# Fewer filler matmuls at eleven places and one-column bias products in three gaps, in a four-layer decoder on eight cores

## The chip, the cores and the metric

The kernel runs on the 8 cores of one Trainium2 chip. Each core computes one of the 8 sequences of the batch, with all weights loaded into its own on-chip memory, and no core talks to another. The metric is the time of the slowest core in microseconds (us); before the change it is 396.49 us, the median of 3 runs (396.38 to 396.58).

## The reference, cut to what matters

`x` is 8 x 256 x 128. Four layers follow each other, each with three residual steps, `x = x + step(layernorm(x))`:

```python
x = x + L0_attn(ln(x))            # gated linear recurrence (hawk) and a gated MLP
x = x + L0_xattn(ln(x), ctx)      # 16 heads, "x0" in the kernel
x = x + L0_ffn(ln(x))             # 15 experts
x = x + L1_attn(ln(x))            # 16 heads, "a1"
x = x + L1_xattn(ln(x), ctx)      # 16 heads with a mask, "x1"
x = x + L1_ffn(ln(x))             # three bidders, "f1"
x = x + L2_attn(ln(x))            # differential attention
x = x + L2_xattn(ln(x), ctx)      # matrix LSTM, "x2"
x = x + L2_ffn(ln(x))             # 8 experts
x = x + L3_attn(ln(x))            # 16 heads with position offsets, "a3"
x = x + L3_xattn(ln(x), ctx)      # 2 x 16 heads, "x3"
x = x + L3_ffn(ln(x))             # tree of routers
```

The bias products belong to `L1_ffn`:

```python
xln = _ln(x, ln1_w, ln1_b)
att_out = sigmoid(xln @ Wr) * (xln @ Wv) @ Wo
rwkv_state = xln @ Ws
x = x + att_out
h = _ln(x, ln2_w, ln2_b)
hr = square(relu(h @ K_rwkv))     # 2 bidders x 512, then @ V_rwkv
out_trans = h @ W1 * sigmoid(rwkv_state @ W2) @ W3
```

The kernel scales the normed tokens by `ln1_w` and `ln2_w`, and applies the additive `ln1_b` and `ln2_b` after the product: `Wr`, `Wv`, `Ws` times `ln1_b`, and `W1` and the eight 128-column blocks of `K_rwkv` times `ln2_b`, are twelve products whose moving operand is one column. Each gives a per-partition bias.

## The kernel before, in words

A core keeps the transposed tokens X (128 features on partitions, 256 tokens in a row) on chip from start to end. Every engine has one instruction stream in program order, written out by hand, and semaphores between the streams. Nothing is planned by a tool: the order of the code is the order on each engine.

A residual step begins with a norm. TensorE centres X (`norm_centre`, L386), ScalarE squares (L389), TensorE averages the squares (`norm_variance`, L393), ScalarE takes log and exp (`norm_invert`, L397 and L399), VectorE multiplies (`norm_scale`, L404 and L406), and TensorE goes on with projections. TensorE thus waits for other engines several times in each step.

Into these waits the kernel puts fillers. `keep_warm(pe, count, bank)` (L381) issues `count` matmuls of 128x256 in bf16 on a constant; their output is read by nobody. TensorE executes them in order ahead of the instruction that has to wait: where the awaited event comes before the last filler is done, the fillers themselves hold up the work behind them.

The places that matter:

- Start: 5 fillers ahead of the first `norm_centre`, 6 ahead of the first `norm_variance`. After it come two transposes of the context (L1316, L1317; they wait for the context's DMA), four products for the gates (L1320) and 7 more fillers ahead of the first projection (L1324).
- x0: 33 fillers between `norm_variance(2)` and the wait for `keys_split`, which GpSimd's two subtractions (L456, L459) raise. Then `stack` (L468) spreads keys over partitions for the heads.
- Ends of the five attentions (x0, a1, x1, a3, x3), in `heads_on_tensor`: 3 fillers ahead of the last `turn_weighed` (L797, it waits for ScalarE's copy L896), and 8 (26 in x3) behind it, ahead of `turn_outputs` (L857, it waits for VectorE's division).
- x1: 5 fillers ahead of `stack_by_part(20)`.
- f1: behind `norm_variance(6)` the twelve bias products (4 at L1472, 8 at L1474), then 4 fillers, then the wait for `normed` and the three projections L1478 to L1480. ScalarE loads the table of sigmoid and computes L1846; VectorE computes L2148 and raises `value_gated`; behind 12 fillers TensorE waits for that with L1483. After `norm_variance(7)` there are 12 fillers. VectorE copies all twelve biases out of PSUM at L2142, behind `norm_scale` 6.
- x2: 34 fillers ahead of the two transposes L1639 and L1640, which wait for a chain of small operations of VectorE and ScalarE (the last is L2302).
- x3: 19 fillers between the output projection (L862) and the `norm_centre` that waits for VectorE's residual sum (L2382).

Of the kernel before, what the change touches and what calls it, by code (L numbers as in the profile page):

```python
# [25 lines left out]
HEADS, HD = 16, 8  # L26
# [93 lines left out]
def build(nc, dram):  # L120
    ctx = ExitStack()
    with ctx:
# [36 lines left out]
        PS = ctx.enter_context(nc.psum_tensor("banks", [128, 8, 512], F32))  # L159
# [5 lines left out]
        def W(name, lo=0, n=None):  # L165
            a, full = W_AT[name]
            return WT[:, a + lo:a + lo + (full if n is None else n)]

        def C(name, i=0, n=1):
            a, _ = C_AT[name]  # L170
            return CL[:, a + i:a + i + n]
# [12 lines left out]
        def small(lo, *shape):  # L184
            return part_of(SM, lo, shape)
# [40 lines left out]
        INNER_LOG, INNER_RSTD = arena(0, T), arena(5376, T)  # L226
        F1_BIAS = small(700, 12)
        f1_confidence = small(0, 2, 4)
# [117 lines left out]
        f1_biases_ready, f1_biases_copied = nc.alloc_semaphore("f1_biases_ready"), nc.alloc_semaphore("f1_biases_copied")  # L346
# [32 lines left out]
        def keep_warm(pe, count, bank):  # L379
            for _ in range(count):  # L380
                nc.tensor.matmul(PS[:, bank, 0:T], ONES16[:, 0:128], ONES16[:, 0:T], start=True, stop=True)  # L381
# [419 lines left out]
        def heads_on_tensor(pe, first, count, values, slot, slots, causal=False, alibi=False, masked=False):  # L801
# [45 lines left out]
            weigh_last(pe, last, range(3, 4), causal)  # L847
            keep_warm(pe, 3, 0)
            turn_weighed(pe, last, last)
            keep_warm(pe, 26 if count > HEADS else 8, 0)  # L850


        def turn_outputs(pe, tokens, groups):

            pe.wait_ge(heads_divided, groups)
            for qt in range(TT):
                last = nc.tensor.transpose(PS[:, 1, 128 * qt:128 * qt + 128], tokens[:, qt, :], K("ident"))  # L857
            last.then_inc(outputs_turned, 1)
# [319 lines left out]
        def weigh_block(dve, n):  # L1178
# [3 lines left out]
                                           op1=ALU.mult).then_inc(blocks_weighted, 1)  # L1182

        def key_bank(i):
            return PS[:, (2, 3, 1, CENTRED, VARIANCE)[i % 5], 0:T]
# [6 lines left out]
        def rectify_key(act, i):  # L1192

            act.wait_ge(keys_multiplied, i + 1)
            nc.scalar.activation(f1_key[:, i, :], key_bank(i), ACT.Relu, bias=F1_BIAS[:, 4 + i:5 + i]).then_inc(keys_rectified, 1)
            if i % 2 == 1:
                act.wait_ge(keys_rectified, i + 1)
                nc.scalar.activation(f1_key[:, i, :], f1_key[:, i, :], ACT.Square).then_inc(keys_squared_by_scalar, 1)
# [72 lines left out]
        with nc.Block() as block:  # L1271
# [29 lines left out]
            def _(pe):  # L1301
# [7 lines left out]
                pe.wait_ge(prepared_by_scalar, 3)  # L1309
                keep_warm(pe, 5, 7)  # L1310
                pe.wait_ge(residual_ready, 1)
                norm_centre(pe, X[:, :])
                keep_warm(pe, 6, 7)
                norm_variance(pe, 0)
# [56 lines left out]
                norm_variance(pe, 2)  # L1371
                keep_warm(pe, 33, 3)
                pe.wait_ge(keys_split, 2)
# [5 lines left out]
                stack(pe, 3)  # L1379
                stack_by_part(pe, 4, 0)  # L1380
                heads_on_tensor(pe, 0, 16, 1, 5, 8, causal=True)
                turn_outputs(pe, OT[:, 0], 4)
                keep_warm(pe, 3, 7)
# [55 lines left out]
                stack_first(pe, 1, 8, 9)  # L1439
                heads_on_tensor(pe, 16, 16, 2, 10, 16)  # L1440
                turn_outputs(pe, OT[:, 0], 8)
                keep_warm(pe, 3, 7)
# [15 lines left out]
                stack(pe, 19)  # L1458
                keep_warm(pe, 5, 7)
                stack_by_part(pe, 20, 2)  # L1460
                pe.wait_ge(mask_copied, 1)
                heads_on_tensor(pe, 32, 16, 3, 21, 24, masked=True)
                turn_outputs(pe, OT[:, 0], 12)
                keep_warm(pe, 3, 7)
# [5 lines left out]
                norm_variance(pe, 6)  # L1470
                for i, (name, bias) in enumerate((("f1_r", "f1_b1"), ("f1_v", "f1_b1"), ("f1_s", "f1_b1"), ("f1_1", "f1_b2"))):
                    nc.tensor.matmul(PS[:, 6, i:i + 1], W(name), C(bias), start=True, stop=True)  # L1472
                for i in range(8):
                    last = nc.tensor.matmul(PS[:, 6, 4 + i:5 + i], W("f1_K", 128 * i, 128), C("f1_b2"), start=True, stop=True)  # L1474
                last.then_inc(f1_biases_ready, 1)
                keep_warm(pe, 4, 7)
                pe.wait_ge(normed, 7)
                nc.tensor.matmul(PS[:, 2, 0:T], W("f1_r"), XN[:, :], start=True, stop=True).then_inc(f1_projected, 1)  # L1478
                nc.tensor.matmul(PS[:, 3, 0:T], W("f1_v"), XN[:, :], start=True, stop=True).then_inc(f1_projected, 1)
                nc.tensor.matmul(PS[:, 0, 0:T], W("f1_s"), XN[:, :], start=True, stop=True).then_inc(f1_projected, 1)  # L1480
                keep_warm(pe, 12, 7)
                pe.wait_ge(value_gated, 1)
                nc.tensor.matmul(PS[:, 1, 0:T], W("f1_o"), f1_value, start=True, stop=True).then_inc(f1_projected, 1)  # L1483
                pe.wait_ge(f1_activated, 2)
                pe.wait_ge(f1_biases_copied, 1)
                nc.tensor.matmul(PS[:, 6, 0:T], W("f1_2"), f1_state, start=True, stop=True).then_inc(f1_projected, 1)
# [4 lines left out]
                norm_variance(pe, 7)  # L1491
                keep_warm(pe, 12, 7)
                for t in range(TT):
# [142 lines left out]
                block_outputs(pe, 3).then_inc(product_ready, 1)  # L1636
                keep_warm(pe, 34, 4)
                pe.wait_ge(mlstm_step, 16)
# [46 lines left out]
                stack_first(pe, 3, 24, 25)  # L1685
                heads_on_tensor(pe, 48, 16, 4, 26, 32, alibi=True)
                turn_outputs(pe, OT[:, 0], 16)
                keep_warm(pe, 3, 7)
# [21 lines left out]
                pe.wait_ge(queries_copied_in, 6)  # L1710
                heads_on_tensor(pe, 64, 32, 5, 41, 48)
                pe.wait_ge(outputs_scaled, 1)
                turn_outputs(pe, OT[:, 1], 24)
                keep_warm(pe, 3, 7)
                project_outputs(pe, "x3_o", 4)
                keep_warm(pe, 19, 7)
                pe.wait_ge(residual_ready, 12)
# [255 lines left out]
            def _(dve):  # L1973
# [160 lines left out]
                copy_stack_by_vector(dve, 19)  # L2134
                heads_on_vector(dve, 32, 16, masked=True)
                dve.wait_ge(outputs_projected, 3)
                nc.vector.scalar_tensor_tensor(out=X[:, :], in0=PROJECTED, scalar=0.0, in1=X[:, :], op0=ALU.add,
                                               op1=ALU.add).then_inc(residual_ready, 1)
                dve.wait_ge(residual_ready, 6)
                norm_scale(dve, 6, PS[:, CENTRED, 0:T], XN[:, :], gain=C("f1_w1"))  # L2140
                dve.wait_ge(f1_biases_ready, 1)
                nc.vector.tensor_copy(F1_BIAS, PS[:, 6, 0:12]).then_inc(f1_biases_copied, 1)  # L2142
                dve.wait_ge(inner_inverted, 1)
# [9 lines left out]
                dve.wait_ge(inner_ready, 2)  # L2153
                nc.vector.tensor_tensor(X[:, :], X[:, :], Y[:, :], ALU.add).then_inc(terms_added, 1)
                norm_scale(dve, 7, PS[:, CENTRED, 0:T], XN[:, :], gain=C("f1_w2"))
                dve.wait_ge(f1_activated, 3)
# [525 lines left out]
```

## Time and profile before

| | us |
|---|---|
| median of 3 runs, slowest core | 396.49 |
| the profiled execution's own time | 394.73 |
| its span on the slowest core (core 7) | 393.2 |
| spans of the eight cores | 388.4 to 393.2 |
| TensorE busy with matmuls, core 7 | 353.6 (90%) |
| weight loads / VectorE / ScalarE / GpSimd busy | 246.9 / 172.2 / 174.4 / 35.0 |
| share of TensorE in the chain that ended last | 75% |
| fillers (line 381): matmuls, busy | 665, 86.8 |

A busy TensorE says little here, since 665 of its 2881 matmuls are fillers. What counts is the end of each run of fillers against the event that the instruction behind them waits for. The granted clock is shown as a share of 2.4 GHz: 1.00 is 2.4 GHz and 0.50 is 1.2 GHz; a value between is a stretch with both. Matmuls are pipelined: in the timeline a row starts with the first of its matmuls and overlaps the row before by up to 0.2 us; the chain gives the same matmuls without the overlap. A matmul on f32 operands shows as two records.

### The profile page before, as it was taken

The page shows a single profiled execution, that of the slowest core. Times are in us where ns is not written, and L with a number is a line of the kernel's source. Part 1 is how long each engine was busy: PE and PEld are TensorE (multiplying, and loading weights), DVE is VectorE, ACT ScalarE, POOL GpSimd, SP SyncE. Part 2 cuts the span into 40 slices and gives each one's busy share as a digit, 9 for nine tenths or more (in the row PEclk, how much of TensorE's full clock was granted, in tenths as well). Part 3 has the DMA queues.
Part 4 walks back from the last instruction along what each step waited for, and adds up shares of the span by engine and source line. Part 5 has one row for each costly group of instructions (what it writes and reads, how often), then busy time and mean ns, then how long its engine had stood idle before and what let it go on. Part 6 is the DMA issues. An engine that isn't in the chain of part 4 may idle for free.

```text
span 393.2 us, 8721 instructions; the slowest of 8 cores (388.4 to 393.2 us)
## 1 busy us (share of the span) xinstructions
PE 353.6 (90%) x2881; PEld 246.9 (63%) x2881; DVE 172.2 (44%) x471; ACT 174.4 (44%) x395; POOL 35.0 (9%) x100
## 2 busy tenths in 40 slices
PE   1979989889998989999999889999998999888896
PEld 1757755667664466765786677877664575444574
DVE  1432383264458325852133333535265247774322
ACT  1476255264337523441565322252157245866231
POOL 0620000042010010000011000000101020110000
PEclk9999999999999999999699999999999999999999
DMA  6999940000000000000000000000000000000000
GB/s 157 336 300 218 353 164 2 2 2 0 2 0 3 3 2 0 2 3 2 0 3 0 3 0 2 2 0 3 0 3 2 2 0 3 3 2 2 2 2 13
DMA packets 4634, 15.63 MB, mean 40 GB/s; under 512 B 651, under 2 KB 2603, under 8 KB 3952
## 3 DMA queue, kind: packets, MB, share of 16 engines
q1 hardware_dynamic: 4592, 15.08, 13.0%
q8 instruction: 25, 0.41, 0.4%
q14 instruction: 17, 0.14, 0.1%
HBM read 14.95 MB, written 0.13 MB: 38 GB/s over the span
## 4 chain that ended last, share of the span: by engine, by line
PE 75%; DVE 10%; issue 7%; ACT 5%; DMA 2%; DVEq 0%; SPq 0%; ACTq 0%; POOL 0%; POOLq 0%
PE banks L381 12%; PE banks L468 8%; PE banks L652 4%; PE banks L762 4%; PE banks L562 3%; PE banks L776 2%; PE banks L797 2%; DVE maxima L944 2%; PE banks L393 2%; PE banks L386 2%; PE banks L645 2%; PE banks L1055 2%; PE banks L1108 2%; PE banks L1122 2%; DMA constants<-in_consts 2%
## 5 line engine op out<-in xcount | busy, mean ns | idle before, releaser
L381 PE MATMUL banks<-constants 128*128 128x256 bf16 x665 | 86.8, 278 | 0.4 <-ACT arena L1756 0.4
L381 PEld LDWEIGHTS banks<-constants 128*128 128x128 bf16 x665 | 65.6, 100 | 16.8 <-issue 3.5
L886 ACT ACTIVATE arena<-banks 128x512 f32<-128x512 f32 x80 | 44.7, 595 | 25.8 <-PE banks L679 22.2
L944 DVE TENSOR_REDUCE maxima<-banks 128x2 f32<-128x512 f32 x73 | 47.1, 687 | 16.9 <-PE banks L562 11.8
L562 PE MATMUL banks<-key_stacks,query_stacks 64*128 64x256 bf16 x192 | 34.4, 267 | 1.2 <-ACT query_stacks L531 0.4
L652 PE MATMUL banks<-query_stacks,key_stacks 64*128 64x256 bf16 x192 | 30.1, 266 | 4.3 <-DVE maxima L944 3.1
L652 PEld LDWEIGHTS banks<-query_stacks,key_stacks 64*128 64x128 bf16 x192 | 14.2, 94 | 17.4 <-issue 17.0
L762 PE MATMUL banks<-arena,values_and_ones 128*32 128x256 f32 (+1 forms) x304 | 22.6, 381 | 0.0
L389 ACT ACTIVATE squared_tokens<-banks 128x256 f32<-128x256 f32 x13 | 5.0, 384 | 39.3 <-PE banks L386 39.3
L468 PE MATMUL banks<-query_parts,query_selectors 128*128 128x256 bf16 x144 | 20.7, 276 | 1.2 <-DVE query_parts L441 0.6
L531 ACT ACTIVATE query_stacks<-banks 128x512 bf16<-128x512 f32 (+1 forms) x26 | 13.4, 530 | 17.0 <-PE banks L468 16.7
L468 PE MATMUL banks<-key_parts,key_selectors 128*128 128x256 bf16 x144 | 19.2, 275 | 0.2 <-issue 0.2
L679 PE MATMUL banks<-maxima_as_rows,minus_selectors 64*128 64x512 bf16 x64 | 19.2, 376 | 0.0
L531 ACT ACTIVATE key_stacks<-banks 128x256 bf16<-128x256 f32 (+1 forms) x22 | 10.0, 479 | 18.7 <-PE banks L468 18.5
L961 POOL TENSOR_TENSOR maxima<-maxima 128x8 f32<-128x8 f32 x38 | 7.6, 199 | 114.3 <-DVE maxima L944 91.7
L468 PEld LDWEIGHTS banks<-query_parts,query_selectors 128*128 128x128 bf16 x144 | 12.0, 96 | 8.1 <-issue 6.2
L375 ACT ACT_TABLE_LOAD x13 | 16.7, 1283 | 0.2
L562 PEld LDWEIGHTS banks<-key_stacks,query_stacks 64*128 64x128 bf16 x192 | 12.2, 94 | 7.2 <-issue 6.1
L404 DVE TENSOR_TENSOR normed_tokens<-banks,inverse_deviation 128x256 f32<-128x256 f32 x10 | 4.2, 425 | 28.2 <-ACT inverse_deviation L399 28.2
L468 PEld LDWEIGHTS banks<-key_parts,key_selectors 128*128 128x128 bf16 x144 | 13.2, 96 | 4.6 <-issue 2.0
L456 POOL TENSOR_TENSOR key_parts<-key_parts 128x256 f32<-128x256 f32 x6 | 3.7, 613 | 127.3 <-ACT key_parts L451 127.3
L972 DVE RECIPROCAL inverse_sums<-banks 128x8 f32<-128x8 f32 x24 | 5.0, 207 | 21.7 <-PE banks L797 21.4
(553 smaller groups left out, 632.7 us busy)
## 6 DMA issues: line engine op xcount, KB each, us to landing
weights<-in_w SPq DMA_DIRECT2D x2, 1378.0 KB, 27.1
weights<-in_w SPq DMA_DIRECT2D x1, 1636.0 KB, 20.3
weights<-in_w SPq DMA_DIRECT2D x1, 1635.5 KB, 14.3
alibi_offsets<-in_offsets SPq DMA_DIRECT2D x2, 512.0 KB
weights<-in_w SPq DMA_DIRECT2D x1, 962.0 KB, 25.3
weights<-in_w SPq DMA_DIRECT2D x1, 961.5 KB, 22.9
key_selectors<-in_kselect SPq DMA_DIRECT2D x1, 768.0 KB, 8.8
query_selectors<-in_qselect SPq DMA_DIRECT2D x1, 768.0 KB, 9.0
```

The source lines that it names most:

```text
L375: nc.scalar.activation(table_scrap[:, i:i + 1], C("one"), function)
L381: nc.tensor.matmul(PS[:, bank, 0:T], ONES16[:, 0:128], ONES16[:, 0:T], start=True, stop=True)
L386: nc.tensor.matmul(PS[:, CENTRED, 0:T], K("centre"), src, start=True, stop=True).then_inc(centred, 1)
L393: nc.tensor.matmul(PS[:, VARIANCE, 0:T], K("mean"), SQ[:, :], start=True, stop=True).then_inc(variance_ready, 1)
L468: last = nc.tensor.matmul(PS[:, bank, T * half:T * half + T], select[:, quarter, half, part, :], top16(parts[:, a % 2, part, :]), start=(p ...
L531: nc.scalar.activation(stack_at(slot)[:, part], PS[:, SLOTS[slot][3], part], ACT.Copy).then_inc(stacks_by_scalar, 1)
L562: return nc.tensor.matmul(out, queries[:, 128 * qt:128 * qt + 128], keys, start=first, stop=False, skip_group_check=True)
L652: nc.tensor.matmul(turned_bank(n)[:, T * kt + first_query:T * kt + T], keys[:, 128 * kt:128 * kt + 128], queries[:, first_query:T], start= ...
L679: return nc.tensor.matmul(turned_bank(n).rearrange("p (k t) -> p k t", k=TT), MINUS[rows, n % PER_GROUP, :], repeated(ROWS[rows, g % 2, :] ...
L762: last = nc.tensor.matmul(PS[32 * j:32 * j + 32, 6, first_query:T], VA[:, kt, n % HEADS, :], PT[:, n % 8, T * kt + first_query:T * kt + T] ...
L886: nc.scalar.activation(PT[:, n % 8, :], turned_bank(n), ACT.Exp, scale=scale).then_inc(heads_raised, 1)
L944: last = nc.vector.tensor_reduce(top, source.rearrange("p (q k) -> p q k", q=TT), AX.X, ALU.max)
```

## The change

It does four things. It lowers counts of fillers: 5 to 0 and 6 to 3 at the start, 33 to 12 in x0, 3 to 1 at the end of each attention, 26 to 24 in x3 (the trailing fillers move out of `heads_on_tensor` to its callers, where they stay 8 in x0, a1 and a3), 5 to 3 in x1, 34 to 28 in x2, 19 to 7 in x3. It moves the four bias products of `ln1_b` and of `W1` to the end of x1's attention, in place of its 8 trailing fillers, and splits the eight of `K_rwkv` into four behind the projections of f1 and four behind `norm_variance(7)`; the fillers there become 13 (from 4), 2 + 2 (from 12) and 4 (from 12). The biases get columns of bank 6 that f1's matmuls don't write. VectorE copies them in two parts, the first ahead of x1's residual sum, the second ahead of `norm_scale` 7, and ScalarE's `rectify_key` waits for the second; TensorE no longer waits for a copy.

```diff
--- before.py
+++ after.py
@@ -224,7 +224,7 @@
         f1_outputs, f1_spread, f1_terms = arena(1024, 256), arena(3840, 256), (arena(4096, 256), arena(4352, 256), arena(4920, 256))
         f1_last_outputs = arena(3584, 256)
         INNER_LOG, INNER_RSTD = arena(0, T), arena(5376, T)
-        F1_BIAS = small(700, 12)
+        F1_BIAS, F1_BIAS_BANK = small(700, 12), PS[:, 6, 496:508]
         f1_confidence = small(0, 2, 4)
         f1_bid = small(32, 2, 3)
         f1_winner = small(96, 2, 3)
@@ -845,9 +845,8 @@
             weigh_last(pe, last, range(3), causal)
             turn_weighed(pe, last - 1, last)
             weigh_last(pe, last, range(3, 4), causal)
-            keep_warm(pe, 3, 0)
+            keep_warm(pe, 1, 0)
             turn_weighed(pe, last, last)
-            keep_warm(pe, 26 if count > HEADS else 8, 0)
 
 
         def turn_outputs(pe, tokens, groups):
@@ -1181,6 +1180,12 @@
                                            scalar=0.1767766952966369, in1=x2_decays[:, n, :], op0=ALU.mult,
                                            op1=ALU.mult).then_inc(blocks_weighted, 1)
 
+        def key_biases(pe, keys):
+            for i in keys:
+                last = nc.tensor.matmul(F1_BIAS_BANK[:, 4 + i:5 + i], W("f1_K", 128 * i, 128), C("f1_b2"), start=True, stop=True)
+            if i == 7:
+                last.then_inc(f1_biases_ready, 1)
+
         def key_bank(i):
             return PS[:, (2, 3, 1, CENTRED, VARIANCE)[i % 5], 0:T]
 
@@ -1192,6 +1197,7 @@
         def rectify_key(act, i):
 
             act.wait_ge(keys_multiplied, i + 1)
+            act.wait_ge(f1_biases_copied, 2)
             nc.scalar.activation(f1_key[:, i, :], key_bank(i), ACT.Relu, bias=F1_BIAS[:, 4 + i:5 + i]).then_inc(keys_rectified, 1)
             if i % 2 == 1:
                 act.wait_ge(keys_rectified, i + 1)
@@ -1307,10 +1313,9 @@
                 pe.wait_ge(first_prepared, 5)
                 nc.tensor.matmul(PS[:, 7, 0:2], K("ones"), PREP[:, 20:22], start=True, stop=True).then_inc(lambdas_summed, 1)
                 pe.wait_ge(prepared_by_scalar, 3)
-                keep_warm(pe, 5, 7)
                 pe.wait_ge(residual_ready, 1)
                 norm_centre(pe, X[:, :])
-                keep_warm(pe, 6, 7)
+                keep_warm(pe, 3, 7)
                 norm_variance(pe, 0)
                 pe.wait_ge(context_loaded, 16)
                 nc.tensor.transpose(PS[:, 6, 0:128], CTM[:, 0, :], K("ident"))
@@ -1369,7 +1374,7 @@
                 project(pe, "x0_k", CTX, KEYS_AT, keys_projected)
                 project_values(pe, "x0_v", CTX)
                 norm_variance(pe, 2)
-                keep_warm(pe, 33, 3)
+                keep_warm(pe, 12, 3)
                 pe.wait_ge(keys_split, 2)
                 stack(pe, 0)
                 stack(pe, 1)
@@ -1379,6 +1384,7 @@
                 stack(pe, 3)
                 stack_by_part(pe, 4, 0)
                 heads_on_tensor(pe, 0, 16, 1, 5, 8, causal=True)
+                keep_warm(pe, 8, 0)
                 turn_outputs(pe, OT[:, 0], 4)
                 keep_warm(pe, 3, 7)
                 project_outputs(pe, "x0_o", 0)
@@ -1438,6 +1444,7 @@
                 project_values(pe, "a1_v", XN)
                 stack_first(pe, 1, 8, 9)
                 heads_on_tensor(pe, 16, 16, 2, 10, 16)
+                keep_warm(pe, 8, 0)
                 turn_outputs(pe, OT[:, 0], 8)
                 keep_warm(pe, 3, 7)
                 project_outputs(pe, "a1_o", 1)
@@ -1456,10 +1463,13 @@
                 project(pe, "x1_q", XN, QUERIES_AT, queries_projected)
                 stack(pe, 18)
                 stack(pe, 19)
-                keep_warm(pe, 5, 7)
+                keep_warm(pe, 3, 7)
                 stack_by_part(pe, 20, 2)
                 pe.wait_ge(mask_copied, 1)
                 heads_on_tensor(pe, 32, 16, 3, 21, 24, masked=True)
+                for i, (name, bias) in enumerate((("f1_r", "f1_b1"), ("f1_v", "f1_b1"), ("f1_s", "f1_b1"), ("f1_1", "f1_b2"))):
+                    last = nc.tensor.matmul(F1_BIAS_BANK[:, i:i + 1], W(name), C(bias), start=True, stop=True)
+                last.then_inc(f1_biases_ready, 1)
                 turn_outputs(pe, OT[:, 0], 12)
                 keep_warm(pe, 3, 7)
                 project_outputs(pe, "x1_o", 2)
@@ -1468,28 +1478,25 @@
                 norm_centre(pe, X[:, :])
                 keep_warm(pe, 5, 7)
                 norm_variance(pe, 6)
-                for i, (name, bias) in enumerate((("f1_r", "f1_b1"), ("f1_v", "f1_b1"), ("f1_s", "f1_b1"), ("f1_1", "f1_b2"))):
-                    nc.tensor.matmul(PS[:, 6, i:i + 1], W(name), C(bias), start=True, stop=True)
-                for i in range(8):
-                    last = nc.tensor.matmul(PS[:, 6, 4 + i:5 + i], W("f1_K", 128 * i, 128), C("f1_b2"), start=True, stop=True)
-                last.then_inc(f1_biases_ready, 1)
-                keep_warm(pe, 4, 7)
+                keep_warm(pe, 13, 7)
                 pe.wait_ge(normed, 7)
                 nc.tensor.matmul(PS[:, 2, 0:T], W("f1_r"), XN[:, :], start=True, stop=True).then_inc(f1_projected, 1)
                 nc.tensor.matmul(PS[:, 3, 0:T], W("f1_v"), XN[:, :], start=True, stop=True).then_inc(f1_projected, 1)
                 nc.tensor.matmul(PS[:, 0, 0:T], W("f1_s"), XN[:, :], start=True, stop=True).then_inc(f1_projected, 1)
-                keep_warm(pe, 12, 7)
+                keep_warm(pe, 2, 7)
+                key_biases(pe, range(4))
+                keep_warm(pe, 2, 7)
                 pe.wait_ge(value_gated, 1)
                 nc.tensor.matmul(PS[:, 1, 0:T], W("f1_o"), f1_value, start=True, stop=True).then_inc(f1_projected, 1)
                 pe.wait_ge(f1_activated, 2)
-                pe.wait_ge(f1_biases_copied, 1)
                 nc.tensor.matmul(PS[:, 6, 0:T], W("f1_2"), f1_state, start=True, stop=True).then_inc(f1_projected, 1)
                 keep_warm(pe, 4, 7)
                 pe.wait_ge(inner_ready, 2)
                 norm_centre(pe, Y[:, :])
                 keep_warm(pe, 5, 7)
                 norm_variance(pe, 7)
-                keep_warm(pe, 12, 7)
+                key_biases(pe, range(4, 8))
+                keep_warm(pe, 4, 7)
                 for t in range(TT):
                     nc.tensor.matmul(PS[:, 0, 8 * t:8 * t + 7], C("f1_b2").to_broadcast([128, 128]), W("f1_bid"),
                                      start=(t == 0), stop=False, skip_group_check=True)
@@ -1634,7 +1641,7 @@
                 block_outputs(pe, 1)
                 block_outputs(pe, 2)
                 block_outputs(pe, 3).then_inc(product_ready, 1)
-                keep_warm(pe, 34, 4)
+                keep_warm(pe, 28, 4)
                 pe.wait_ge(mlstm_step, 16)
                 nc.tensor.transpose(PS[:, 2, 0:128], x2_normed[:, 0, :], K("ident"))
                 nc.tensor.transpose(PS[:, 2, 128:256], x2_normed[:, 1, :], K("ident")).then_inc(tiles_transposed, 1)
@@ -1684,6 +1691,7 @@
                 project_values(pe, "a3_v", XN)
                 stack_first(pe, 3, 24, 25)
                 heads_on_tensor(pe, 48, 16, 4, 26, 32, alibi=True)
+                keep_warm(pe, 8, 0)
                 turn_outputs(pe, OT[:, 0], 16)
                 keep_warm(pe, 3, 7)
                 project_outputs(pe, "a3_o", 3)
@@ -1709,11 +1717,12 @@
                 stack_by_part(pe, 40, 4)
                 pe.wait_ge(queries_copied_in, 6)
                 heads_on_tensor(pe, 64, 32, 5, 41, 48)
+                keep_warm(pe, 24, 0)
                 pe.wait_ge(outputs_scaled, 1)
                 turn_outputs(pe, OT[:, 1], 24)
                 keep_warm(pe, 3, 7)
                 project_outputs(pe, "x3_o", 4)
-                keep_warm(pe, 19, 7)
+                keep_warm(pe, 7, 7)
                 pe.wait_ge(residual_ready, 12)
                 norm_centre(pe, X[:, :])
                 keep_warm(pe, 6, 7)
@@ -2133,13 +2142,13 @@
                 split_queries(dve, 2, QUERIES_AT, C("zero"))
                 copy_stack_by_vector(dve, 19)
                 heads_on_vector(dve, 32, 16, masked=True)
+                dve.wait_ge(f1_biases_ready, 1)
+                nc.vector.tensor_copy(F1_BIAS[:, 0:4], F1_BIAS_BANK[:, 0:4]).then_inc(f1_biases_copied, 1)
                 dve.wait_ge(outputs_projected, 3)
                 nc.vector.scalar_tensor_tensor(out=X[:, :], in0=PROJECTED, scalar=0.0, in1=X[:, :], op0=ALU.add,
                                                op1=ALU.add).then_inc(residual_ready, 1)
                 dve.wait_ge(residual_ready, 6)
                 norm_scale(dve, 6, PS[:, CENTRED, 0:T], XN[:, :], gain=C("f1_w1"))
-                dve.wait_ge(f1_biases_ready, 1)
-                nc.vector.tensor_copy(F1_BIAS, PS[:, 6, 0:12]).then_inc(f1_biases_copied, 1)
                 dve.wait_ge(inner_inverted, 1)
                 nc.vector.tensor_tensor(Y[:, :], PS[:, CENTRED, 0:T], INNER_RSTD, ALU.mult).then_inc(inner_scaled, 1)
                 dve.wait_ge(f1_activated, 1)
@@ -2152,6 +2161,8 @@
                 nc.vector.tensor_tensor(Y[:, :], Y[:, :], PS[:, 1, 0:T], ALU.add).then_inc(inner_ready, 1)
                 dve.wait_ge(inner_ready, 2)
                 nc.vector.tensor_tensor(X[:, :], X[:, :], Y[:, :], ALU.add).then_inc(terms_added, 1)
+                dve.wait_ge(f1_biases_ready, 2)
+                nc.vector.tensor_copy(F1_BIAS[:, 4:12], F1_BIAS_BANK[:, 4:12]).then_inc(f1_biases_copied, 1)
                 norm_scale(dve, 7, PS[:, CENTRED, 0:T], XN[:, :], gain=C("f1_w2"))
                 dve.wait_ge(f1_activated, 3)
                 nc.vector.tensor_tensor(f1_bid, f1_confidence[:, :, 0:3], C("f1_cap", 0,
```

## Rows read from the trace of the kernel before

**Rows 1.** Spans and granted clock, three of the eight cores.
```profile
core 0: 392.0 us, clock 0.990
...
core 4: 388.4 us, clock 1.000
...
core 7: 393.2 us, clock 0.991
```

**Rows 2.** One-us windows of f1, core 7: stretch, length, busy us by engine, clock, DMA.
```profile
190.00:191.00 1.00, 1.00 (x7) 1.00 (x8) 0.00 (x0) 0.98 (x2) 0.00 (x0) 0.59 0.00 0
...
197.00:198.00 1.00, 1.00 (x7) 0.80 (x6) 0.19 (x1) 0.00 (x0) 0.00 (x0) 1.00 0.00 0
```

**Rows 3.** Chain that ended last, f1, core 7: start, us, what.
```profile
188.31 0.79 PE banks L1472 x8
189.09 2.30 PE banks L1474 x16
...
194.83 2.44 PE banks L381 x12
```

**Rows 4.** Timeline of f1, core 7: start, us, engine, line, operation, idle before it.
```profile
189.50 0.48 DVE L406 SCALAR_TENSOR_TENSOR normed_tokens<-banks,columns,inverse_deviation 128x256 f32<-128x256 f32 x1 [3.30 <-ACT inverse_deviation L399]
...
190.28 1.28 ACT L375 ACT_TABLE_LOAD   x1
...
191.57 0.20 ACT L375 ACTIVATE table_scrap<-columns 128x1 f32<-128x1 f32 x1
...
197.10 0.60 PE L1483 MATMUL banks<-arena,weights 128*128 128x256 f32 x2
```

**Rows 5.** Timeline of f1 on core 4.
```profile
190.59 0.47 ACT L1846 ACTIVATE arena<-banks,small_arena 128x256 f32<-128x256 f32 x1
...
191.31 0.48 DVE L2148 SCALAR_TENSOR_TENSOR arena<-banks,small_arena,arena 128x256 f32<-128x256 f32 x1 [1.08 <-ACT arena L1846]
...
192.50 0.60 PE L1483 MATMUL banks<-arena,weights 128*128 128x256 f32 x2
```

**Rows 6.** Chain of x0, core 7.
```profile
38.73 3.60 PE banks L381 x33
```

**Rows 7.** Timeline of x0, core 7: GpSimd's second subtraction.
```profile
39.32 0.61 POOL L459 TENSOR_TENSOR key_parts<-key_parts 128x256 f32<-128x256 f32 x1
```

**Rows 8.** Chain of the start, core 7.
```profile
9.60 1.22 PE banks L381 x5
10.82 0.85 PE banks L386 x2
...
15.17 0.64 PE banks L1324 x2
```

**Rows 9.** Context's DMA on core 7: its issue, and us from issue to landing.
```profile
3.40 0.43 SPq L1280 DMA_DIRECT2D context_tokens<-in_ctx  x1
...
context_tokens<-in_ctx SPq DMA_DIRECT2D x1, 128.0 KB, 9.3
```

**Rows 10.** End of x3, core 7, chain.
```profile
372.42 2.07 PE banks L381 x19
```

**Rows 11.** The same stretch, timeline: VectorE's residual sum.
```profile
372.54 0.48 DVE L2382 SCALAR_TENSOR_TENSOR residual<-banks,columns,residual 128x256 f32<-128x256 f32 x1 [2.21 <-PE banks L862]
```

**Rows 12.** Chain of x1, core 7.
```profile
148.59 0.55 PE banks L381 x5
```

**Rows 13.** Timeline, core 7: the waits behind the fillers of three places.
```profile
138.11 0.41 PE L797 MATMUL banks<-constants,arena 128*128 128x128 f32 x2 [0.46 <-ACT arena L896]
...
254.79 0.30 PE L1639 MATMUL banks<-constants,arena 128*128 128x128 f32 x1 [0.55 <-DVE arena L2302]
...
370.63 0.41 PE L857 MATMUL banks<-constants,outputs_by_token 128*128 128x128 f32 x2 [0.89 <-DVE outputs_by_token L2379]
```

**Rows 14.** Timeline of x2, core 0: its 34 fillers.
```profile
248.63 5.18 PE L381 MATMUL banks<-constants 128*128 128x256 bf16 x34
```

**Rows 15.** Core 2 near the start: an idle TensorE, timeline.
```profile
26.78 1.19 PE L1340 MATMUL banks<-arena,weights 128*128 128x256 f32 x2 [2.49 <-DVE arena L2028]
```

## The prediction

> **What bounds the kernel now.** I read the spans first. The eight cores run the same program on other data, and they differ by 4.8 us [rows 1]: core 4 ends at 388.4 with a mean clock of 1.000, the slowest, core 7, at 393.2 with 0.991. So the metric is set by a core that loses time at 1.2 GHz. Windows of one us say where. In core 7 the clock is 1.00 until 190, 0.59 in the next us, and back at 1.00 at 197 [rows 2]. TensorE is never idle in that stretch; what came before the fall is the chain of bias products, 8 + 16 records of one column, 0.79 + 2.30 us [rows 3]. Core 4 runs the same instructions and doesn't fall. Cores 3, 5, 6 and 7 fall there for some 7 us, core 0 for 3.5. Second, the chain that ended last is three quarters TensorE, and some links of it are fillers: 3.60 us for 33 of them [rows 6], 2.44 for 12 [rows 3], 2.07 for 19 [rows 10], 1.22 for 5 [rows 8]. A filler on the chain isn't hidden. It costs what lies between the awaited event and its end. Third, where the row behind the fillers shows idle time [rows 13], the fillers end early and taking some away is worth nothing.
>
> **The change part by part** (core 7's times; a filler costs 3.60 / 33 = 0.109 us).
>
> f1, up to L1483. Before, the first bias product starts at 188.31 and L1483 at 194.83 + 2.44 = 197.27 [rows 3]. Now 13 fillers follow the variance, 1.42 us, to 189.73. The normed tokens are there at 189.50 + 0.48 = 189.98 [rows 4], so the projections start at about 190.12 (0.14 from a VectorE end to a matmul is usual in these rows) and take 3 x 0.43 at 2.4 GHz (half of the 0.85 of a two-record f32 matmul at 1.2 GHz [rows 8]), to 191.41. Then 4 fillers and 8 one-column records, 0.44 + 0.79 to 0.90, to 192.7. ScalarE gets there no earlier: its table load runs to 191.56 and the small activation behind it to 191.77 [rows 4]. Sigmoid can start at 191.8. From its start to VectorE's L2148 are 0.72 us and L2148 takes 0.48 [rows 5], so the value is there at 193.0 and L1483 starts at 193.14. That is 4.1 us earlier. Core 4, which never fell, checks the split: its L2148 ends at 191.79 while its L1483 waits for fillers until some 192.67 (192.50 by the timeline's overlap) [rows 5], so 0.8 us of the 4.1 are fillers that overrun, and 3.3 are the low clock. The bound of this term is 0.8 (the fall stays) to 4.1.
>
> Here a rule of the Trainium skill speaks against the gain. The page ScalarE: Activation LUTs, section What ACT_TABLE_LOAD costs, adds a drain of some 1.38 us to each load of 1283 ns. By it sigmoid would start near 193.2 and the gain would be 2.7. The trace decides against it: the load takes 1.28, and the next activation starts 0.01 behind its end [rows 4], so I give it a chance of 0.01 and the time of 389.6.
>
> Moved products. The four at the end of x1 take 0.79 us in place of 8 fillers' 0.87, under VectorE's division; in the same place of a1, TensorE's turned sums and the division take longer than the 8 fillers. VectorE's copy of four columns (0.17 us for the twelve-column one) then stands between its last division and the residual sum, where VectorE is idle for 1.97 us. Cost nothing; uncovered it would be 0.17. The last four keys follow `norm_variance(7)` with 0.79 to 0.90; ScalarE's log and exp take 1.2 us until VectorE's `norm_scale` 7. The copy of eight columns is queued ahead of that on VectorE and ends within 0.1 us of the time when `norm_scale` could start. TensorE, ScalarE's keys and everything of f1 wait for that norm, so the bounds are 0 and +0.3; I take 0. The eight added waits on ScalarE find their semaphore raised.
>
> x0. The second subtraction of GpSimd ends at 39.32 + 0.61 = 39.93 [rows 7]; the 33 fillers end at 38.73 + 3.60 = 42.33 [rows 6]. Twelve end at 38.73 + 1.31 = 40.04. Gain 2.29. The queries' norm is ready at 40.3, while the two stacks run (1.37), and both copying engines are idle: nothing is late next. Bounds 2.0 to 2.4.
>
> End of x3. VectorE's sum ends at 372.54 + 0.48 = 373.02 [rows 11]; 19 fillers end at 374.49 [rows 10], 7 at 373.18. Gain 1.31, and all behind it is one chain to the store.
>
> x1. Five fillers, 0.55 us, run while the first two parts of the queries are already there [rows 12]. Two fewer give 0 to 0.22, since a bank's copy by ScalarE ends close behind; I take 0.2.
>
> Start. Without the 5 fillers `norm_centre` starts 1.22 earlier [rows 8]. But the context lands at 3.40 + 9.3 = 12.7 [rows 9], and its two transposes stand ahead of the gates (0.87), of 7 fillers (0.76) and of L1324. The first projection then starts at 12.75 + 0.22 + 0.87 + 0.76 = 14.6, not 13.9: 0.55 earlier than 15.17. In the other cores the context lands 7.0 to 8.9 us after its issue, and they gain 0.6 to 1.1. Lower bound -0.9: the clock, which here rises at some 12.7 (`norm_centre` still takes 0.85), rises later and the gates run at 1.2 GHz. I take 0.55.
>
> Attention ends (five times 3 to 1, and 26 to 24) and x2 (34 to 28): TensorE is idle behind these fillers for 0.46, 0.89 and 0.55 us [rows 13], so it will be idle longer and nothing starts earlier. Cost nothing at 2.4 GHz. In a core where the clock falls in x2 the 34 fillers take 5.18 us [rows 14] and end 0.96 late (L1631 to L1639 takes 7.83 there, 6.87 in core 4); six fewer, 0.65 at the restored clock, leave 0.3.
>
> Sum for core 7: 4.1 + 2.3 + 1.3 + 0.55 + 0.2 = 8.5, span 384.7. The slowest core may be another: core 0 [rows 1] gives up 1.7 + 0.8 in f1, 2.3, 1.3, 0.2, 0.9 at the start and 0.65 in x2, and ends at 384.1; core 2 (391.2) has no fall in f1 and ends at 384.9. So the span of the slowest falls by 8.3. The profiled execution took 394.73 by its own time, 1.5 above its span and 1.8 below the median of the runs. I take the same 8.3 off the median: **388.2 us**.
>
> **The rivals.** (a) The fall of the clock in f1 stays or moves to 200 us, where the last keys' products, four fillers and seven-column products follow each other. For it: that stretch holds some 2.0 us of narrow products among 2.5. Against: before, the products stood in one piece of 3.1 us, and even so three cores kept 2.4 GHz. It costs 3.3 on some core, 388.2 + 3.3 = 391.5. (b) The start gives nothing or loses, by a late context or a late clock, or the clock falls in the idle time ahead of L1340, which exists now and made core 2 fall (two records took 1.19 us) [rows 15]. The first costs 0.6 to 1.4, the second 1.3: 389.5. (c) More than the sum: the executions outside the profile have one core with both falls, f1 and x2, as core 0 has; then x2's 0.65 counts too and the start's 0.9: 387.2. (d) Slower than before. The thinned attention ends are idle for 0.46 to 0.54 us, and soon for 0.7, between narrow 32-column products; with 5 such ends, each fall costs up to 3.3. It decides from three falls in one core: 388.2 + 9.9 = 398.1; two give 394.8. Against it: at these ends no core falls now, though idle time is there, and only 0.2 us is added to each. The Trainium skill's rule, in TensorE: Matmul & The Clock Gate, section Why this matters for your kernels, is that idle gaps of TensorE bring the low clock back; core 2's fall agrees [rows 15], the one of f1, at a busy TensorE, has no gap at all.
>
> **How the numbers follow.** Forecast (387.5 to 389.0): 0.60. (c): 0.11. (b): 0.13. (a): 0.11, the drain: 0.01. (d): 0.04, of which slower than before 0.02. The range must leave out no more than 0.2: 386.6 to 391.6 holds the forecast, (c) with 0.6 to spare for the terms' upper bounds, (b) and, since (a) is as likely as (c), (a) too. A measurement of this kernel can tell 0.2%, 0.8 us, from no change. Faster by more: 0.97; same: 0.01; slower: 0.02.
>
> **What would show it.** In the profile after: L1478 takes 0.43 per matmul, no window of f1 has a clock below 1.00, and from the variance's end to L1483 are 4.8 us on every core. The 12 fillers of x0 end within 0.2 us of GpSimd's second subtraction, and the 7 of x3 as close to L2382. Idle time ahead of L797 grows by about 0.22, ahead of L1639 by 0.65, with the clock at 1.00. L1324 starts near 14.6 in a core with a late context. The prediction is wrong if a span doesn't shrink by the filler terms (2.3 and 1.3 are on every core), or if another stretch shows 0.50.

## The result and the profile after

| | before | after |
|---|---|---|
| median, slowest core | 396.51 us (4 runs beside those of after) | 390.86 us (389.65 to 391.27) |
| the profiled execution's own time | 394.73 | 390.5 |
| span of the slowest core (core 7 in both) | 393.2 | 389.0 |
| fillers (line 381): matmuls, busy | 665, 86.8 | 589, 79.7 |

The ratio is 0.9853, with a 95% interval of 0.9829 to 0.9876. The kernel is 5.65 us faster. The forecast was 8.3 us, to 388.2; the time lies inside the range (386.6 to 391.6) and 2.7 us above the forecast. In the profiled executions the span of core 7 fell by 4.2 us, about half of the 8.3 forecast for the slowest span. What follows takes these two spans apart; it speaks of one execution of each kernel.

Spans and granted clock of the cores after, to be read against [rows 1]:

```profile
core 0: 387.0 us, clock 0.991
...
core 2: 386.6 us, clock 0.991
core 3: 388.1 us, clock 0.982
core 4: 387.5 us, clock 0.995
...
core 7: 389.0 us, clock 0.987
```

The mean clock did not rise. Core 4 had 1.000 and has 0.995; core 7 had 0.991 and has 0.987, although its fall in f1 is gone. So the low clock went elsewhere. To find where, I took the start of each `norm_variance` (L393) from the timelines of TensorE of both kernels. Between two of them the same work is done, so the difference of the two distances is what the change did to that stretch. A minus is a gain.

| stretch (between variances) | core 0 | core 2 | core 3 | core 4 | core 7 | forecast, core 7 |
|---|---|---|---|---|---|---|
| start to the variance of x0 | +0.81 | -0.33 | -0.67 | +2.30 | +0.50 | -0.55 |
| x0 | -1.87 | -1.89 | -1.87 | -1.85 | -1.87 | -2.29 |
| a1 | -0.14 | -0.13 | -0.14 | -0.14 | -0.15 | 0 |
| x1, up to the variance of f1 | -0.32 | -0.31 | +0.69 | -0.29 | -0.29 | -0.2 |
| f1, up to `norm_variance(7)` | -2.34 | -0.69 | -3.93 | -0.68 | -4.01 | -4.1 |
| rest of f1 | +0.27 | +0.28 | +0.27 | +0.27 | +0.26 | 0 (bound +0.3) |
| the attention behind f1, no edit | +0.19 | +0.21 | +0.36 | +0.20 | +0.35 | none |
| x2 | -0.65 | -0.65 | +1.93 | 0.00 | +1.89 | 0 |
| a3 | -0.05 | 0.00 | +0.16 | +0.01 | +0.16 | 0 |
| x3, up to the last variance | -1.09 | -1.09 | -1.04 | -0.76 | -1.06 | -1.31 |

Stretches that are left out differ by under 0.07 us, but for +0.17 on core 0 behind the last variance. Core 7's column sums to -4.2, which is its span. Two of the table's entries carry most of the miss: the start, 1.05 us worse than forecast on core 7, and x2, 1.89 worse.

**f1.** The chain that ended last, core 7, after (start, us, what):

```profile
185.82 0.68 PE banks L393 x2
...
187.69 0.49 DVE normed_tokens L406
...
188.32 0.67 PE banks L1483 x2
188.99 0.43 PE banks L1484 x2
189.42 0.43 PE banks L1485 x2
189.85 0.22 PE banks L381 x2
190.07 0.79 PE banks L1185 x8
190.85 0.24 PE banks L381 x2
191.09 0.10 issue
191.20 0.67 PE banks L1490 x2
```

L1483 to L1485 are the three projections (1478 to 1480 before), L1185 four of the bias products of `K_rwkv`, L1490 the product that waits for VectorE's value (L1483 before). From the variance's end, 186.50, to L1490 are 4.7 us, where I had forecast 4.8. Windows of one us of the same core and stretch (length, busy us of PE, PEld, DVE, ACT, POOL, then the clock and DMA) have no low clock left, against [rows 2]:

```profile
187.00:188.00 1.00, 0.91 (x9) 0.57 (x6) 0.32 (x1) 0.84 (x3) 0.00 (x0) 1.00 0.00 0
...
190.00:191.00 1.00, 1.00 (x11) 0.81 (x9) 0.43 (x1) 0.98 (x3) 0.00 (x0) 1.00 0.00 0
...
192.00:193.00 1.00, 1.00 (x8) 0.71 (x7) 0.82 (x2) 0.20 (x1) 0.00 (x0) 1.00 0.00 0
```

**The start.** TensorE's timeline on core 7 (start, us, engine, line, operation, idle time before it and what ended it):

```profile
7.37 0.45 PE L1310 MATMUL banks<-constants,kept 128*128 128x128 f32 x1 [7.37 <-DMA constants<-in_consts]
...
8.77 1.19 PE L386 MATMUL banks<-residual,constants 128*128 128x256 f32 x2 [0.52 <-DVE residual L1994]
9.75 0.85 PE L381 MATMUL banks<-constants 128*128 128x256 bf16 x3
10.58 1.19 PE L393 MATMUL banks<-squared_tokens,constants 128*128 128x256 f32 x2
11.57 0.42 PE L1321 MATMUL banks<-constants,context_tokens 128*128 128x128 f32 x1
...
11.99 1.91 PE L1325 MATMUL banks<-columns,weights 128*128 128x256 f32 x4
13.70 1.48 PE L381 MATMUL banks<-constants 128*128 128x256 bf16 x7
15.02 0.60 PE L1329 MATMUL banks<-normed_tokens,weights 128*128 128x256 f32 x2
...
27.17 0.67 PE L1345 MATMUL banks<-arena,weights 128*128 128x256 f32 x2 [2.49 <-DVE arena L2037]
27.68 1.78 PE L381 MATMUL banks<-constants 128*128 128x256 bf16 x11
29.25 1.06 PE L393 MATMUL banks<-squared_tokens,constants 128*128 128x256 f32 x2
30.10 2.68 PE L381 MATMUL banks<-constants 128*128 128x256 bf16 x15
32.62 0.60 PE L1351 MATMUL banks<-normed_tokens,weights 128*128 128x256 f32 x2
```

The first matmul starts 0.94 us earlier than before (7.37 against 8.31) because the constants land earlier, which the change has no part in. That is 0.94 of the 4.2 us of core 7's span, and luck: on the other cores the first matmul comes between 1.71 us earlier and 0.45 later. From it to the first projection (L1329 now, L1324 before) are 7.65 us, against 6.83. `norm_centre` does start 0.91 sooner behind the first matmul. Then the engine is still slow: L1325's four records take 1.71 us by the chain, at 1.2 GHz, where the same four took 0.87, and the variance 1.19 where it took 0.59. From L386 to the first projection are 6.25 us, before 4.52. Of the eight cores, 0, 2 and 3 lie 0.2 to 0.6 us closer to the first matmul with their first projection than before, core 1 is 0.1 farther, and cores 4 to 7 are 0.7 to 2.0 farther.

A second loss follows. One-us windows of core 7 behind the idle time ahead of L1345:

```profile
27.00:28.00 1.00, 0.83 (x5) 0.69 (x6) 0.00 (x0) 0.89 (x2) 0.00 (x0) 1.00 0.96 246
28.00:29.00 1.00, 1.00 (x9) 0.80 (x7) 0.47 (x2) 0.42 (x1) 0.00 (x0) 0.74 0.92 218
29.00:30.00 1.00, 1.00 (x5) 0.68 (x3) 0.38 (x1) 0.00 (x0) 0.00 (x0) 0.50 1.07 222
```

TensorE had been idle for 2.49 us, and the clock is at 0.50 for 3.4 us. From L1345 to L1351 are 5.45 us, against 4.41 before on this core: 1.04 us. Seven of the eight cores have this fall now (all but core 6), for 1.0 to 1.4 us each. Before, core 2 alone had it [rows 15]. The idle time itself is hardly changed (2.76 before on core 7, 2.49 after). What changed ahead of it on core 7 is that the engine came to 2.4 GHz later; that this makes the fall is argued, not shown. Two cores speak against lateness alone: core 3 reaches its first projection 6.33 us behind its first matmul, sooner than any core did before (6.48 to 7.32), and falls; core 6 comes latest of all, at 8.70 us, and does not. Nor is it the length of the idle time, which before was 2.48 to 2.53 us on four cores that kept their clock.

**x2.** Core 7, TensorE's timeline, and the windows of the same stretch:

```profile
243.13 0.39 PE L1168 MATMUL banks<-weights,arena 128*128 128x33 f32 x2
...
246.63 5.03 PE L381 MATMUL banks<-constants 128*128 128x256 bf16 x28
251.50 0.27 PE L1646 MATMUL banks<-constants,arena 128*128 128x128 f32 x1
```

```profile
243.00:244.00 1.00, 1.00 (x9) 1.00 (x8) 0.31 (x1) 0.18 (x1) 0.00 (x0) 0.76 0.00 0
244.00:245.00 1.00, 1.00 (x7) 1.00 (x6) 0.00 (x0) 0.00 (x0) 0.00 (x0) 0.50 0.00 0
...
249.00:250.00 1.00, 1.00 (x6) 0.70 (x5) 0.90 (x4) 0.20 (x1) 0.00 (x0) 0.50 0.00 0
250.00:251.00 1.00, 1.00 (x10) 0.83 (x8) 0.47 (x2) 0.31 (x2) 0.00 (x0) 0.83 0.00 0
```

Here TensorE is busy to the full (1.00 of each us), with products of 33 columns, when its clock falls. It stays low for 6.8 us, over the rest of these products and the 28 fillers, which then take 5.03 us where they take 3.22 on core 4. The trace also shows that the six fillers less have no part in it. The clock falls within 243 to 244, ahead of the fillers (246.63), and is back at 2.4 GHz within 250 to 251, ahead of the end of the 28th (251.5). All that TensorE executes in x2 up to that moment is the same in both kernels. What differs is what came before x2, and so when these products run, and the execution itself. Cores 3 and 7 have this fall now and had none before; cores 0, 1 and 2 fall for 3.4 us in both kernels and gain 0.65 from the six fillers less.

**The end of x1.** Core 3's windows behind the last `turn_weighed` (L797, 178.75) and the four products that were moved there (L1471, 179.00 to 179.95):

```profile
180.00:181.00 1.00, 0.73 (x5) 0.46 (x5) 0.16 (x1) 0.38 (x1) 0.00 (x0) 1.00 0.00 0
181.00:182.00 1.00, 0.88 (x4) 0.65 (x5) 0.10 (x1) 0.00 (x0) 0.00 (x0) 0.83 0.06 16
182.00:183.00 1.00, 1.00 (x6) 0.79 (x5) 0.33 (x1) 0.00 (x0) 0.00 (x0) 0.50 0.00 0
```

Cores 3 and 6 fall here for 3.4 us and lose 1.0 and 1.3 us against the other cores' -0.3. No core did before. Two edits stand just ahead: the idle time before L797, 0.68 us where it was 0.54, because of the two fillers less, and the one-column products in place of eight fillers. The trace does not separate them. In sum, the cores with a fall were, before: five in f1, three in x2, one at the start. After: none in f1, five in x2 (two of them twice as long), seven at the start, two at the end of x1.

### The profile page after: what moved, and what is told of

It reads as the page before. It is cut to its first block, busy times and chain, and to the rows that moved or that the text cites. A ratio compares the mean times of both kernels' runs of the same rounds, so it can differ in the third digit from the quotient of the medians.

```text
span 389.0 us, 8578 instructions; the slowest of 8 cores (386.6 to 389.0 us)
## 1 busy us (share of the span) xinstructions
PE 348.8 (90%) x2805; PEld 242.0 (62%) x2805; DVE 172.4 (44%) x472; ACT 174.2 (45%) x395; POOL 34.6 (9%) x100
## 4 chain that ended last, share of the span: by engine, by line
PE 76%; DVE 9%; issue 7%; ACT 5%; DMA 1%; DVEq 0%; SPq 0%; ACTq 0%; POOLq 0%; POOL 0%
PE banks L381 11%; PE banks L468 8%; PE banks L652 5%; PE banks L762 4%; PE banks L562 3%; PE banks L393 3%; PE banks L776 3%; PE banks L797 2%; PE banks L386 2%; PE banks L645 2%; DVE maxima L943 2%; PE banks L1054 2%; PE banks L1107 2%; PE banks L1121 2%; PE banks L679 2%
## 5 line engine op out<-in xcount | busy, mean ns | idle before, releaser
L381 PE MATMUL banks<-constants 128*128 128x256 bf16 x589 | 79.7, 282 | 0.0
L381 PEld LDWEIGHTS banks<-constants 128*128 128x128 bf16 x589 | 59.4, 102 | 16.4 <-issue 3.3
L943 DVE TENSOR_REDUCE maxima<-banks 128x2 f32<-128x512 f32 x73 | 47.3, 688 | 16.4 <-PE banks L562 11.3
L562 PE MATMUL banks<-key_stacks,query_stacks 64*128 64x256 bf16 x192 | 34.5, 268 | 1.0 <-ACT query_stacks L531 0.8
L562 PEld LDWEIGHTS banks<-key_stacks,query_stacks 64*128 64x128 bf16 x192 | 12.1, 94 | 7.0 <-issue 5.9
L797 PE MATMUL banks<-constants,arena 128*128 128x128 f32 x48 | 10.1, 292 | 5.7 <-ACT arena L895 3.3
```

The lines of the kernel that those rows point to most:

```text
L562: return nc.tensor.matmul(out, queries[:, 128 * qt:128 * qt + 128], keys, start=first, stop=False, skip_group_check=True)
L797: last = nc.tensor.transpose(by_token(g)[:, 128 * qt:128 * qt + 128], RAW[:, g % GROUPS, 128 * qt:128 * qt + 128], K("ident"))
L943: last = nc.vector.tensor_reduce(top, source.rearrange("p (q k) -> p q k", q=TT), AX.X, ALU.max)
```

## The experiments

There are none. No further kernel was run on the chip, so each cause below rests on the comparison of the two traces, and the text says where a trace shows it and where it is only argued. These are the questions that stay open, each with the run that would settle it; none was tried.

- Do the missing fillers at the start make the fall ahead of L1345? Two kernels would tell: the changed one with the 5 and 6 fillers put back, and the one before with only these taken out.
- Would wide fillers in the 2.5 us ahead of L1345 prevent that fall? The changed kernel with more than its 42 fillers there would tell.
- Are the falls at the end of x1 made by the four one-column products, by the longer idle time ahead of L797, or by the place of the core in time? The changed kernel with 8 fillers behind the four products, and one with 3 fillers ahead of L797, would tell.
- Which of the edits ahead of x2 lets cores 3 and 7 fall there for 6.8 us? The changed kernel with the fillers of one place at a time put back would tell.
- Did spreading the bias products keep the clock in f1, or the new times alone? The changed kernel with the eight products of `K_rwkv` in one piece again would tell.
- Is the +0.27 us in the rest of f1 the price of ScalarE's eight added waits? One wait ahead of the first key, in place of eight, would tell.

## Why the prediction was right or wrong, step by step

**f1, 4.1 us forecast: held.** The traces show 4.01 on core 7, 4.01 and 4.02 on cores 5 and 6, 3.93 on core 3, and on cores 1, 2 and 4, which had not fallen, 0.68 to 0.69 for the 0.8. Core 0, with 1.7 + 0.8 forecast, gave 2.34. Each was 0.1 to 0.2 less than forecast. The chain shows why: L1490 takes 0.67 us as a matmul that waited, where one that follows others without a gap takes 0.43. I had counted starts and not this. The rule of the Trainium skill on a drain behind a table load (ScalarE: Activation LUTs, section What ACT_TABLE_LOAD costs) would have made this gain 2.7; the trace disagrees with it here, since 4.0 came. That the one-column products in one piece had caused the fall before is still an inference: their spreading and the new times came together, and x2 shows that a fall can come without an edit of the products around it.

**x0, 2.29 us: mis-sized, 1.87 on core 7.** The chain of x0 after:

```profile
38.80 0.43 PE banks L393 x2
39.23 1.31 PE banks L381 x12
40.54 0.04 issue
40.58 1.53 PE banks L468 x12
```

The 12 fillers take 1.31, as forecast, and the end against GpSimd's second subtraction (39.82 + 0.61 = 40.43) is 0.1 late, inside my 0.2. By the chain, the stack starts 1.35 behind the variance's end instead of 3.60, a gain of 2.25. But I had written that nothing is late next, and this row says otherwise:

```profile
44.83 0.84 PE L468 MATMUL banks<-query_parts,query_selectors 128*128 128x256 bf16 x6
46.00 0.32 PE L562 MATMUL banks<-key_stacks,query_stacks 64*128 64x256 bf16 x2 [0.32 <-ACT query_stacks L531]
```

TensorE waits 0.32 for ScalarE's copy of a stack. That wait costs next to nothing, though: by the timeline, from the first stack to the first L562 are 5.42 us, and before they were 5.41 (42.17 to 47.58), with 0.26 of idle time. The losses stand before and behind it. The stack behind fillers started 0.16 under them in the timeline, the one that waited doesn't, so the gain is 2.09 there and 2.08 at the first L562. From that to the next stack are 0.98 us, before 0.86, and another 0.09 goes later in the heads: 1.87. Why the heads are slower is open. Both my bounds (2.0 and 2.4) were above what came.

**x3, 1.31 us: mis-sized, 1.06.** Timeline and chain after, to be read against [rows 10, 11]:

```profile
369.43 0.48 DVE L2393 SCALAR_TENSOR_TENSOR residual<-banks,columns,residual 128x256 f32<-128x256 f32 x1 [2.17 <-PE banks L861]
```

```profile
369.31 0.77 PE banks L381 x7
370.08 0.65 PE banks L386 x2
```

The seven fillers end at 370.08, 0.17 behind VectorE's sum, as forecast, and their run is 1.30 shorter. L386, the `norm_centre` behind them, takes 0.65, and it took 0.43 when the 19 fillers ran straight into it. So 0.22 us of the fillers' overrun was not lost before: the matmul that followed at once was shorter by it. Whoever takes the fillers' end minus the event's end as the gain must take off 0.2 where the matmul then waits. Core 4 gained 0.76, since it had lost 0.33 ahead of the fillers. A step of 0.36 us without an edit stands in the last heads of both cores: on core 7 L987 on VectorE starts 0.46 us behind L981, where the same pair before had 0.1. On core 7 earlier heads were 0.3 faster and hide it.

**x1, 0.2 us: held.** 0.20 of the 0.29 is there when the first L562 starts; the other 0.08 comes later in the stretch.

**Moved products at 0: the upper bound came, +0.27 on every core.** The products and the copies are not what is late. ScalarE's timeline, core 7, after:

```profile
197.59 0.91 ACT L1201 ACTIVATE arena<-banks,small_arena 128x256 f32<-128x256 f32 x2 [0.41 <-PE banks L1195]
198.87 0.42 ACT L1204 ACTIVATE arena<-arena 128x256 f32<-128x256 f32 x1 [0.37 <-ACT arena L1201]
```

The first two keys are rectified (L1201) on time; the square behind them, L1204, starts 0.37 us after its own engine's last result, before 0.08 (203.37 + 0.91 to 204.36). All that follows is 0.27 late. Each L1201 now has a second wait ahead of it, but the square has none new. Much the same is seen 17 us later on VectorE, where the code is the same in both kernels:

```profile
214.60 0.69 DVE L2228 TENSOR_REDUCE small_arena<-banks 128x2 f32<-128x512 f32 x1 [1.35 <-PE banks L1545]
215.75 0.17 DVE L2231 TENSOR_SCALAR small_arena<-small_arena 128x2 f32<-128x2 f32 x1 [0.46 <-DVE small_arena L2228]
```

Before, L2231's instruction followed 0.11 us behind the reduction (220.17 + 0.69 to 220.97), now 0.46. This is the +0.2 to +0.36 of the attention behind f1. Other such steps, in places without an edit, are -0.14 in a1's heads and +0.14 in a3's. A cause that lies in the instruction streams, whose contents moved, would fit all four, but nothing here shows it. The eight waits are therefore not proven to be the price either.

**The start, 0.55 us gained: wrong in direction on core 7.** The step that failed is the value I took between the bounds. I took the context's landing as the limit and set the first projection at 14.6; it started at 15.02. On core 7 the context landed 7.9 us after its issue this time, at 11.3, and not 9.3 us after it, so the two transposes didn't wait for it (L1321 follows the variance with no idle time). What came late was the clock, which I had only as the lower bound: the norm, the gates and part of seven fillers ran at 1.2 GHz. Counted from the first matmul, core 7 lost 0.82 up to L1329, close to my lower bound of -0.9; core 6, with the context late as well, lost 1.95 and passed it. The Trainium skill (TensorE: Matmul & The Clock Gate, section Why this matters for your kernels) has the idle gaps of TensorE bring the low clock back. The trace does not bear this out for the late rise: between its first matmul and its first projection core 7's TensorE is idle for 0.52 us, and before it was for 0.41. That the missing fillers delayed the rise is argued.

**The idle time ahead of L1340, now L1345: under-weighted.** It was the second form of rival (b), with a chance of 0.13 together with the first. It came on seven cores, at 1.0 to 1.4 us, where I had written 1.3. I had seen that idle time and the one core that fell, and taken the other seven cores' clock as settled.

**x2 at 0 (0.65 in a core with a fall): held where the fall was of the old length, and missed on the cores that matter.** Cores 0, 1 and 2 gained 0.64 to 0.65. Idle time ahead of the transposes grew from 0.54 to 1.20 on core 4 with the clock at 1.00, as forecast (0.65). But on cores 3 and 7 a new fall of 6.8 us cost 1.9. Core 7 sets the time, so this alone is 1.9 of the 4.3 us that its span lacks to the forecast sum of 8.5.

**Attention ends at 0: held but for the falls at the end of x1.** Idle time ahead of L797 grew by 0.22, from 0.46 to 0.68 at the end of a1, and L797 stands as far behind as before:

```profile
136.59 0.41 PE L797 MATMUL banks<-constants,arena 128*128 128x128 f32 x2 [0.68 <-ACT arena L895]
```

**The rivals.** (a), the fall stays in f1 or moves to 200 us, didn't come: no core falls there. (b) is what happened, in both its forms; on core 7 the two cost 1.9 us together (0.82 and 1.04), and the earlier constants gave 0.94 back. (c) had no part. (d) came in part: the end of x1 is one of its five thinned ends, and cores 3 and 6 fall there, for 1.0 and 1.3 us and not up to 3.3. Three falls in one core at such ends did not come; but core 3 has three falls in all (start, end of x1, x2), with a clock of 0.982, and is still 4.2 us faster than before, 1.71 of it by its earlier first matmul. I had set the falls behind one another as rivals with one place each. What came is one kind of event at several places at once.

**The signs of being wrong: both came.** The prediction calls itself wrong if a span doesn't shrink by the filler terms, 2.3 + 1.3, or if another stretch shows 0.50. The spans of cores 1 and 4 fell by 3.1 and 0.9 us, and 0.50 shows ahead of L1351, at the end of x1, and in x2 on two more cores. The step that failed is the one that gave the clock a price in f1 only and took it as settled elsewhere; for all eight cores f1 itself is as forecast, L1490 starting 5.38 to 5.46 us behind the start of the variance (L1483 before: 6.14 to 9.47).

**The sum for core 7.** Forecast 8.5, found 4.2. The terms I had: -1.05 at the start (0.55 forecast, 0.50 lost), -0.42 in x0, -0.25 in x3, -0.1 in f1. The ones I had at zero: -0.26 in the rest of f1, -0.35 in the attention behind it, -1.89 in x2, -0.16 in a3, and +0.15 and +0.09 in a1 and x1. Together 4.2; the rest is rounding. The low clock is 2.9 of it at least (1.04 ahead of L1351, 1.89 in x2). And the 4.2 found hold the 0.94 of the earlier constants; without them it would be some 3.3.

**The median.** I took the span's difference off the median. The median fell by 5.65, the span by 4.2. The profiled execution of before had been 1.8 below the median, that of after 0.4 below. So it is in part luck that the time lies inside the range: the span's fall of 4.2 taken off the median of before, as I did with the 8.3, gives 392.3, and the range ends at 391.6. The core that is slowest changes among the executions of after: in one, core 6 and core 5 lead with 389.7 and 389.6, in another core 1 with 388.1. So which core has how many falls differs between executions, and the profile shows one draw.

**The clock over all cores: not gained.** The mean clocks of the eight cores lack 0.059 in sum to 1.000 in the profiled execution of before, and 0.052 to 0.073 in the four executions of after, of which none has a core at 1.000. So nothing on record shows less time at 1.2 GHz after the change. The mean span of the eight cores fell by 3.9 us, close to what the overruns of the fillers alone gave (1.87 in x0, 1.06 in x3, 0.68 in f1, 0.29 in x1). The 3.3 us that the forecast gave to the clock in f1 came there on the cores that had fallen, but the falls at other places cost about as much.

## What to carry to other kernels

Take fillers off where they end behind the event, and count the gain as their overrun less some 0.2 us, since a matmul that follows fillers at once is shorter (0.43 against 0.65) than one that waited. Treat each idle or narrow stretch of TensorE as a place where the clock may fall, for all the cores together, also in stretches that were at full clock in the profile before: a fall that is removed at one place may be found at the next (here the clock over all cores gave nothing), and fillers ahead of the first real work may be what brings the clock up. When a cost has a bad bound that the trace makes plausible (here the late clock), price the forecast with it on the slowest core.

## What the runs showed of the hardware that was not expected

- A stretch with a busy TensorE doesn't keep the clock: in x2 it is 1.00 busy and the granted clock goes to 0.50, for 6.8 us on two cores and 3.4 on three.
- Behind nearly the same idle time (2.5 to 2.8 us ahead of L1340 or L1345) the clock fell on one core of eight before, and on seven after. On core 7 it had come up later at the start; whether that is the cause is open, since the core that came up latest, 6, is the one that did not fall.
- The same products at the same code can run at either clock: in x2 on cores 3 and 7 the clock falls and comes back ahead of the place of the only edit there, so it was not that edit that moved the fall, but the times at which the products run, or the draw of the execution.
- Steps of up to 0.36 us arise in places without an edit, on ScalarE and VectorE, between an instruction and its successor on the same engine: 0.46 us where it was 0.11. Their cause is open.
